# Gated cross-attention and a mixture of experts on one core: routing in two groups of batches, scatters from on-chip rows into a table with room for every token, and a shared chunk inside the drain

## The chip, the cores and the metric

One Trainium2 chip, one core. The metric is the device time of one execution in microseconds. The kernel before takes 646.04 us (median of 3 runs, 645.99 to 648.94).

## What is computed

16 batches of 112 rows with 256 channels go through gated cross-attention against 375 context rows per batch, then through a feed-forward layer with one shared expert and 8 special ones, of which each row takes its best two. Biases are left out here.

```python
x = x + tanh(g_xattn) * cross_attention(layernorm(x), ctx)     # 16 heads of 16; softmax over the 112 queries
n = layernorm(x)
routing = softmax(n @ router_w.T)                              # 8 experts
sel_w, sel_idx = top_k(routing, 2); sel_w /= sel_w.sum()
shared = gelu(n @ shared_w1.T) @ shared_w2.T                   # 256 -> 1024 -> 256
x = x + tanh(g_ffn) * (shared + sum_k sel_w[k] * expert[sel_idx[k]](n))
```

All of it is float32.

## The kernel before, in words

Each engine has its own program, written out by hand; semaphores tie them together. `phase1` walks steps b = -1 to 18 on every engine; in step b an engine does its share of batch b and of the neighbours (batch b+1's projections, batch b-1's last values, the second normalisation of batches b-2 and b-3).

**Attention.** Per batch there are three context tiles of 125 rows. For each one PE computes `scores` (L380) into PSUM banks 0 to 3, DVE takes maxima and subtracts (L790 to L794), ACT takes exponentials (`exps`, L649, L653), POOL folds sums and scales V (L1005, L996), and PE computes `values` (L394). `scores` of a tile waits for the exponentials of the tile before, since both use the same banks. After the third tile ACT copies the output (`copy_oT`, L672) and PE projects it (`project_o`, L455). DVE adds the residual (L817) and takes the variance (L821 to L826), POOL normalises (`normalise_x2`, L1017, L1021), PE transposes (`turn_xn2`, L414), ACT copies to `xn2T` (`copy_xn2T`, L662). Steps 16 to 18, in which no new batch starts, are called the drain here. SP loads the context two batches ahead, a piece of the experts' second weights in each step, and stores each normalised batch to `xn2_d` in HBM (L302). In step 3 it issues one DMA that zeroes the row table `slots_d`, 35 tiles of 128 rows (L289).

**Routing.** PE computes the logits of all batches (L464, 8 columns each) in bits between attention work, the last with batch 15. Then DVE goes through one chain of some 35 small operations over all 16 batches: logits, ACT's exponential (L707), best two experts and one-hot `hits` (L889), on PE a running count per expert (`ranks`, L553, L555), and from it each row's slot (`slot_i`, L909) and each tile's expert (`tile_e`, L914). The table is dense: expert e's rows begin at the first free tile after those of expert e-1, so no slot is known before all are counted.

**Scatter.** SP brings `xn2_d` back, batch by batch, into four staging tiles (L309), and POOL sends each batch twice to `slots_d` with an indirect DMA (L1059, 32 in all), once for each chosen expert.

**Shared expert, first half.** Meanwhile PE works on shared chunks 0 to 3 of 224 rows (two batches): `shared_hidden` (L533) into banks 0 to 3, ACT's gelu (L716), `shared_out` (L544) into banks 4 and 5, DVE's `shared_add` (L923). The order is hidden 0, ranks, hidden 1, out 0, out 1, hidden 2, hidden 3, out 2, out 3.

**Tiles.** 35 tiles: SP loads 128 rows of `slots_d` (`load_rows`, L327) and the expert's first weights (1 MB, `load_w1`, L336); PE transposes (`turn_rows`, L572), computes hidden (L581) and result (L594); ACT copies (L725) and takes the gelu; DVE adds the bias (L933); SP stores to `y_d`. At the end POOL gathers the two results of each row (L1065, 32 indirect DMAs) while PE does shared chunks 4 to 7, and DVE combines.

ScalarE's table of functions is loaded by ACT_TABLE_LOAD where the compiler finds that the next function needs another one.

## Time and profile before

| | |
|---|---|
| median of 3 runs | 646.04 us |
| the profiled execution | 646.75 us |
| its span, first to last instruction | 644.8 us |
| between the two | 1.95 us |
| PE busy | 605.9 us (94%) |
| DVE, ACT, POOL busy | 275.7, 330.0, 242.6 us |
| mean granted TensorE clock | 0.978 of 2.4 GHz |
| moved by DMA | 85.13 MB |

Times in the views are microseconds from the span's start, unless marked ns. PE is TensorE's matmuls, PEld its weight loads, DVE VectorE, ACT ScalarE, POOL GpSimd, SP the engine that issues most DMAs, SPq its queue. A float32 matmul of the program shows as two in the trace. An idle time with an arrow names what ended it.

### The profile page before, as it was taken

To read this page: it belongs to the slowest core of one execution; us is meant where nothing else is said; L and a number is where in the kernel's file an instruction comes from. 1 tells how busy PE (TensorE), PEld (TensorE's weight loads), DVE (VectorE), ACT (ScalarE), POOL (GpSimd) and SP (SyncE) were. 2 spreads that over 40 slices of the span, in tenths; PEclk is the share of its full clock that TensorE was granted. 3 is DMA by queue.
4 is the path that set the end of the run, shared out by engine and by line. 5 is a ranking of instruction groups with operands and counts; after the bars stand their busy time and mean duration, and the time that the engine had idled before them with its cause. 6 is when DMAs were issued, how large, how long until landed. Compare 5 with 4: busy or idle time off the path is not lost.

```text
span 644.8 us, 15502 instructions
## 1 busy us (share of the span) xinstructions
PE 605.9 (94%) x5223; PEld 505.2 (78%) x5224; DVE 275.7 (43%) x547; ACT 330.0 (51%) x1313; POOL 242.6 (38%) x331
## 2 busy tenths in 40 slices
PE   3788999999999998799979999999999999999997
PEld 2556666666666667698869999999999999998895
DVE  1899999999999997341000000000000000000072
ACT  2588889989999987141214443333333443332130
POOL 3456877777677775327710000000000000002771
PEclk9999999999999998699979999999999999999999
DMA  8423841211111110257536545554555545521351
GB/s 219 125 82 141 266 157 53 83 52 49 49 49 50 50 30 11 63 165 234 170 142 229 172 167 191 195 176 165 175 207 177 172 167 195 192 99 46 94 166 55
DMA packets 40309, 85.13 MB, mean 132 GB/s; under 512 B 5365, under 2 KB 26562, under 8 KB 35650
## 3 DMA queue, kind: packets, MB, share of 16 engines
q1 hardware_dynamic: 36384, 76.76, 36.1%
q0 software_dynamic: 3072, 7.34, 3.7%
q8 instruction: 30, 0.49, 0.3%
q10 hardware_dynamic: 802, 0.36, 0.2%
q14 instruction: 21, 0.17, 0.1%
HBM read 67.93 MB, written 16.52 MB: 131 GB/s over the span
## 4 chain that ended last, share of the span: by engine, by line
PE 44%; POOL 10%; issue 4%; DMA 2%; DVE 1%; POOLq 0%; ACT 0%; DVEq 0%; ACTq 0%; SPq 0%
PE bank L581 20%; PE bank L594 19%; POOL slots_d L1059 5%; POOL W L1065 5%; PE bank L572 1%; PE bank L533 1%; PE bank L544 1%; PE bank L464 1%; DMA slots_d<-work,slot_i 1%; PE bank L394 0%; DMA W<-y_d,slot_i 0%; POOL work L1021 0%; DMA work<-slots_d 0%; PE bank L455 0%; DMA y_d<-work 0%
## 5 line engine op out<-in xcount | busy, mean ns | idle before, releaser
L649 ACT ACTIVATE W<-bank,work 125x112 f32<-125x112 f32 x384 | 129.6, 362 | 34.1 <-DVE work L790 34.1
L1065 POOL DMA_INDIRECT W<-y_d,slot_i x32 | 31.3, 977 | 274.8 <-DMA y_d<-work 265.4
L581 PE MATMUL bank<-work,W 128*128 128x128 f32 x1120 | 133.1, 278 | 0.0
L581 PEld LDWEIGHTS bank<-work,W 128*128 128x128 f32 x1120 | 130.3, 195 | 0.1
L594 PE MATMUL bank<-W,work 128*128 x560 | 126.5, 379 | 0.0
L933 DVE TENSOR_TENSOR work<-bank,b_s 128x256 f32<-128x256 f32 x35 | 14.9, 425 | 246.7 <-PE bank L594 246.7
L733 ACT ACTIVATE work<-bank,b_s 128x128 f32<-128x128 f32 x280 | 79.8, 368 | 76.3 <-PE bank L581 76.3
L594 PEld LDWEIGHTS bank<-W,work 128*128 128x128 f32 x560 | 103.8, 190 | 12.7
L649 ACT ACTIVATION_READ_ACCUMULATOR W<-bank,work 125x1 f32 x384 | 82.6, 215 | 0.0
L725 ACT ACTIVATE work<-bank 128x256 f32<-128x256 f32 x35 | 13.5, 384 | 99.4 <-PE bank L572 99.4
L996 POOL TENSOR_TENSOR W<-W,work 125x128 f32<-125x128 f32 x96 | 37.0, 406 | 67.1 <-DVE work L804 67.1
L380 PE MATMUL bank<-W 32*125 32x224 f32 x768 | 49.8, 373 | 10.9 <-ACT W L649 9.8
L423 PE MATMUL bank<-W 128*128 128x375 f32 x128 | 49.2, 507 | 9.6 <-DMA W<-in_wkv 9.3
L790 DVE TENSOR_REDUCE work<-bank 125x4 f32<-125x448 f32 x96 | 55.1, 616 | 6.7 <-PE bank L380 6.6
L544 PE MATMUL bank<-WS,work 128*112 128x256 f32 x256 | 56.2, 379 | 0.3 <-DVE xall L923 0.3
L1005 POOL TENSOR_TENSOR W<-W 125x448 f32<-125x448 f32 x48 | 54.3, 1132 | 4.7 <-ACT W L653 4.7
L716 ACT ACTIVATE work<-bank,small 128x224 f32<-128x224 f32 x64 | 25.1, 444 | 58.1 <-PE bank L533 58.1
L430 PE MATMUL bank<-W 128*125 128x256 f32 x192 | 49.8, 396 | 4.0 <-DVE work L817 4.0
L544 PEld LDWEIGHTS bank<-WS,work 128*112 128x112 f32 x256 | 45.2, 177 | 10.3 <-DVE xall L923 0.7
L794 DVE TENSOR_TENSOR W<-bank,work 125x896 f32<-125x896 f32 x48 | 52.4, 1092 | 1.7
L533 PE MATMUL bank<-xn2T,WS 128*128 128x224 f32 (+1 forms) x256 | 51.8, 364 | 1.0 <-DVE work L933 1.0
L380 PEld LDWEIGHTS bank<-W 32*125 32x125 f32 x768 | 33.0, 181 | 24.7 <-ACT W L649 17.3
(98 smaller groups left out, 716.1 us busy)
## 6 DMA issues: line engine op xcount, KB each, us to landing
W<-in_w SPq DMA_DIRECT2D x35, 1024.0 KB, 4.8
W<-in_w SPq DMA_DIRECT2D x32, 256.0 KB, 3.7
W<-in_ctxT SPq DMA_DIRECT2D x16, 375.0 KB, 3.1
slots_d<-W SPq DMA_DIRECT2D x1, 4480.0 KB, 18.1
work<-slots_d SPq DMA_DIRECT2D x35, 128.0 KB, 2.0
y_d<-work SPq DMA_DIRECT2D x35, 128.0 KB, 1.7
WS<-in_ws SPq DMA_DIRECT2D x4, 512.0 KB, 5.1
xall<-in_x SPq DMA_DIRECT2D x4, 448.0 KB, 14.1
```

The source lines that it names most:

```text
L380: last = mm(S[:, r, g * HR * TQ:(g + 1) * HR * TQ], kT[b % 2][rows, g, kt * KR:(kt + 1) * KR], qbd[b % 2][rows, g, :, :], start=True, stop ...
L430: last = mm(at[0:KR, (kt - tiles[0]) * E:(kt - tiles[0] + 1) * E], ctx_s[b % 2][:, c, kt * KR:(kt + 1) * KR], wkv_s[:, c, E:2 * E], start= ...
L533: last = mm(bank[:, f // 2, (f % 2) * CH:(f % 2 + 1) * CH], WS[:, c * FF + f * P:c * FF + (f + 1) * P], xn2T[:, c, bass.ds(n * CH, CH)], s ...
L544: last = mm(HTp[0:TQ, k, 0:E], hTs[par][:, f, k * TQ:(k + 1) * TQ], WS[:, W1N + f * E:W1N + (f + 1) * E], start=(f == 0), stop=(f == FC - 1))
L581: last = mm(Hp[par][:, f // 4, (f % 4) * P:(f % 4 + 1) * P], W1[par][:, c * FF + f * P:c * FF + (f + 1) * P], xT[par][:, c, :], start=(c = ...
L594: last = mm(Yp[par][:, 0:E], hTe[par][:, f, :], W2[:, bass.ds(e, 1), f * E:(f + 1) * E].rearrange("p a n -> p (a n)"), start=(f == 0), sto ...
L649: last = nc.scalar.activation(prob[n % PRING][:, h, :], S[:, h // 4, (h % 4) * TQ:(h % 4 + 1) * TQ], ACT.Exp, bias=mx[n % 2][:, h:h + 1], ...
L733: last = nc.scalar.activation(hTe[par][:, f, :], Hp[par][:, f // 4, (f % 4) * P:(f % 4 + 1) * P], ACT.Gelu_apprx_tanh, bias=b1_s[:, bass.d ...
L790: nc.vector.tensor_reduce(m[:, r, :], heads[:, r, :, :], AX.X, ALU.max, negate=True).then_inc(maxa_done, 1)
L794: nc.vector.tensor_tensor(prob[n % PRING][:, HA:H, :].rearrange("k (r h) q -> k r h q", r=2), heads[:, 2:4, :, :], m[:, 2:4, :].unsqueeze( ...
L1005: nc.gpsimd.tensor_tensor(half, prob[n % PRING][:, HA:H, 0:TQ // 2], prob[n % PRING][:, HA:H, TQ // 2:TQ], ALU.add).then_inc(half_done, 1)
L1065: nc.gpsimd.indirect_dma_start(out=yg[b][k], out_offset=None, in_=y_d, in_offset=bass.IndirectOffsetOnAxis(ap=slot_i[:, b, k:k + 1], axis= ...
```

## The change

- The row table `slots_d` gets room for all 14 tiles of rows (16 x 112 / 128, `CAP`) for every expert, and one tile of zeros: 113 tiles. A row's slot is its expert's base (a constant, `room`) plus its rank. A slot so needs only the counts of the batches ahead of it. `y_d` stays dense; so there are `slot_i` for the scatter, `slot_y` for the gather, and `tile_r`, the place of each of the 35 tiles in the table, which SP reads ahead of every row load.
- Zeroing is done in ten DMAs, one in each of steps 4 to 13, after that step's context and weight loads.
- Routing is done in two groups: batches 0 to 11 and 12 to 15. PE computes the logits of the first group in one row in step 15, ahead of `scores(15, 1)`.
- The normalised rows stay on chip (`xn2`, one tile for all batches) and are scattered from there; `xn2_d`, its stores, the staging loads and their waits are gone. POOL scatters the first group (24 DMAs) as soon as `slots_ready` says so, then the second (8).
- Shared chunk 0 moves into the drain; ACT does its gelus there and then loads the table for the exponential again.
- The 16 last pieces of weights are issued in one row after `project_o(15)`.

The two engines on which the prediction rests, as the program issues its instructions. First TensorE, from the end of attention, before (L464 logits, L455 project_o, L394 values, L414 turn_xn2, L533 shared_hidden):

```order
L464 MATMUL bank<-small,xn2T 112x8 x12
L455 MATMUL bank<-W 112x256 x2
L394 MATMUL bank<-W 32x112 x16
L414 MATMUL bank<-cst,work 128x112 x2
L464 MATMUL bank<-small,xn2T 112x8 x2
L394 MATMUL bank<-W 32x112 x16
...
L414 MATMUL bank<-cst,work 128x112 x2
L464 MATMUL bank<-small,xn2T 112x8 x2
L533 MATMUL bank<-xn2T,WS 128x224 x16
```

and the same place in the changed kernel, from project_o(14) (L450 project_o, L389 values, L409 turn_xn2, L470 shared_hidden, L479 half a shared_out, L460 logits, L492 and L494 ranks, L375 scores further up):

```order
L450 MATMUL bank<-W 112x256 x2
L389 MATMUL bank<-W 32x112 x16
L409 MATMUL bank<-cst,xn 128x112 x2
L470 MATMUL bank<-xn2T,WS 128x224 x8
L389 MATMUL bank<-W 32x112 x16
L470 MATMUL bank<-xn2T,WS 128x224 x8
L450 MATMUL bank<-W 112x256 x2
L409 MATMUL bank<-cst,xn 128x112 x2
L479 MATMUL bank<-WS,work 112x256 x8
L460 MATMUL bank<-small,xn2T 112x8 x6
L492 MATMUL bank<-work 112x96
```

Chunk 0 now stands around `values(15, 2)` and ahead of the first group's ranks; before, it stood behind all logits.

Second ScalarE, from the last exponentials of attention, before (L672 copy_oT, L662 copy_xn2T, L707 the routing exponential, L716 shared gelu):

```order
L649 ACTIVATE W,work<-bank,work 125x112 x8
L653 ACTIVATE W<-W 125x896
L662 ACTIVATE xn2T<-bank 128x2x112
L672 ACTIVATE W<-bank 128x224
L662 ACTIVATE xn2T<-bank 128x2x112 x2
L707 ACTIVATE work<-work 112x128
L716 ACT_TABLE_LOAD
L716 ACTIVATE work<-bank,small 128x224 x32
```

and in the changed kernel (L731 the routing exponential, L674 copy_xn2T, L684 copy_oT, L725 shared gelu, L740 a one-column exponential that brings its table back):

```order
L731 ACTIVATE work<-work 112x96
L674 ACTIVATE xn2T<-bank 128x2x112
L684 ACTIVATE W<-bank 128x224
L725 ACT_TABLE_LOAD
L725 ACTIVATE work<-bank,small 128x224 x8
L740 ACT_TABLE_LOAD
L740 ACTIVATE small<-small 112x1
L674 ACTIVATE xn2T<-bank 128x2x112 x2
L731 ACTIVATE work<-work 112x32
L725 ACT_TABLE_LOAD
L725 ACTIVATE work<-bank,small 128x224 x24
```

There are three table loads where there was one, and the copies of the last two batches stand behind chunk 0's gelus.

The diff, cut to what is spoken of:

```diff
-SLOTS = TILES * P
+CAP = B * TQ // P
+ROWS = NE * CAP + 1
+BA = 12
+ZERO = 4
...
+        xn2 = sb("xn2", [TQ, B, E])
...
+            pieces_of_slots = [(k * ROWS // 10, (k + 1) * ROWS // 10) for k in range(10)]
...
-                if has(b - 2):
-                    sp.wait_ge(xn2_ready, b - 1)
-                    sp.dma_start(xn2_d[b - 2], xn2[b % 2]).then_inc(xn2_stored[b % 2], 16)
+                if ZERO <= b < ZERO + len(pieces_of_slots):
+                    zero_slots(b - ZERO)
...
-            for k in range(2):
-                sp.wait_ge(xn2_stored[k], 16 * (B // 2 - 1))
-            for b in range(4):
-                stage_rows(b)
             sp.wait_ge(op_ps, B)
-            sp.wait_ge(slots_zeroed, 16)
-            for k in range(16, 26):
+            for k in range(16, 32):
                 sp.dma_start(pieces[:, k, :], w2[k]).then_inc(w_in, 16)
...
             def load_rows(i, par):
-                sp.dma_start(xg[par], slots_d[bass.ds(i * P, P), :]).then_inc(xg_in[par], 16)
+                r = nc.sync.value_load(tile_r[0:1, bass.ds(i, 1)], min_val=0, max_val=ROWS - 1)
+                sp.dma_start(xg[par], slots_d[bass.ds(r * P, P), :]).then_inc(xg_in[par], 16)
...
# TensorE
+                if b == B - 1:
+                    for k in range(BA):
+                        logits(k)
                 if has(b):
                     scores(b, 1)
...
+            def drain(b):
+                turn_xn2(b - 3)
+                if b == B:
+                    pe.wait_ge(ws_in, 64)
+                    pe.wait_ge(expa_done, PAIRS)
+                    pe.wait_ge(sub_done, PAIRS)
+                    shared_hidden(0, range(0, 4))
+                    values(B - 1, 2)
+                    shared_hidden(0, range(4, FC))
+                    project_o(B - 1)
+                if b == B + 1:
+                    pe.wait_ge(hTs_sb, FC)
+                    pe.wait_ge(oT_ready, B)
+                    shared_out_half(0, 0, 0)
+                    pe.wait_ge(xn2T_sb, B - 1)
+                    for k in range(BA, B - 1):
+                        logits(k)
+                    ranks(0)
+                if b == B + 2:
+                    logits(B - 1)
+
             phase1(step)
...
+            pe.wait_ge(x2_ready, B)
+            shared_out_half(0, 0, 1)
             shared_hidden(1)
+            pe.wait_ge(slots_ready, 1)
+            ranks(1)
+            shared_hidden(2)
+            shared_out(1, 1)
+            shared_out(2, 0)
+            shared_hidden(3)
+            shared_out(3, 1)
...
# ScalarE
+            def first_gelu():
+                act.wait_ge(v_sb, 2 * B)
...
+                shared_gelu(0, 0)
+                nc.scalar.activation(warm, mhalf, ACT.Exp)
+
+            phase1(step)
+            route_exp(1)
...
# VectorE
+                if b == 3:
+                    rank_operands()
...
+                if b == B:
+                    route_choice(0)
...
+                if b == B - 1:
+                    route_logits(0)
                 if has(b - 1):
                     residual(b - 1)
...
             phase1(step)
+            route_slots(0)
+            route_logits(1)
+            route_choice(1)
+            route_slots(1)
+            route_tiles()
+            route_results()
...
# GpSimd
+            pool.wait_ge(slots_zeroed, 16 * 10)
+            for k, (first, last) in enumerate(GROUPS):
+                pool.wait_ge(slots_ready, k + 1)
+                for b in range(first, last):
+                    for j in range(TOP):
+                        nc.gpsimd.indirect_dma_start(out=slots_d, out_offset=bass.IndirectOffsetOnAxis(ap=slot_i[:, b, j:j + 1], axis=0),
+                                                     in_=xn2[:, b, :], in_offset=None).then_inc(scattered, 16)
```

In step 16 `route_choice(0)` stands between `variance(14)` and `residual(15)` on VectorE; `shared_add(0)` to `shared_add(3)` stand behind `route_results`. `shared_out(n)` waits on TensorE for `shared_done` of chunk n-1 as before.

## Rows read from the trace of the kernel before

**Rows 1.** Chain that ended last, in order of time, around the first expert tile
```profile
285.25 1.20 POOL slots_d L1059
...
324.12 4.16 DMA slots_d<-work,slot_i
328.37 1.91 DMA work<-slots_d
...
332.34 5.88 PE bank L581 x32
338.44 3.57 PE bank L581 x32
```

**Rows 2.** Timeline of PE: start, us, engine, line, shapes, count, idle before
```profile
244.81 1.04 PE L380 MATMUL bank<-W 32*125 32x224 f32 x16 [1.04 <-ACT W L649]
...
247.38 2.53 PE L464 MATMUL bank<-small,xn2T 128*112 128x8 f32 x24
...
258.98 1.72 PE L394 MATMUL bank<-W 125*32 125x112 f32 x32
...
263.97 1.79 PE L455 MATMUL bank<-W 128*112 128x256 f32 x4 [0.48 <-ACT W L672]
...
271.02 8.56 PE L533 MATMUL bank<-xn2T,WS 128*128 128x224 f32 x32
...
279.47 0.95 PE L555 MATMUL bank<-work 112*112 112x128 bf16 x16
280.28 6.30 PE L533 MATMUL bank<-xn2T,WS 128*128 128x224 f32 x32
286.42 13.98 PE L544 MATMUL bank<-WS,work 128*112 128x256 f32 x64
...
330.37 0.66 PE L572 MATMUL bank<-cst,work 128*128 128x128 f32 x2 [4.06 <-DMA work<-slots_d]
```

**Rows 3.** Stretches of 2 us: length, busy PE PEld DVE ACT POOL (x instructions), PEclk, DMA share, GB/s
```profile
250.00:252.00 2.00, 1.62 (x43) 1.30 (x47) 1.74 (x6) 0.85 (x4) 1.77 (x3) 0.93 0.00 0
254.00:256.00 2.00, 2.00 (x12) 2.00 (x12) 1.00 (x3) 1.29 (x5) 0.74 (x3) 0.50 0.20 57
264.00:266.00 2.00, 2.00 (x9) 1.62 (x10) 0.20 (x1) 0.00 (x0) 0.03 (x1) 0.66 0.20 57
```

**Rows 4.** Timeline of POOL: scaling V for values(15, 1)
```profile
255.26 0.77 POOL L996 TENSOR_TENSOR W<-W,work 125x128 f32<-125x128 f32 x2 [1.33 <-DVE work L804]
```

**Rows 5.** Timeline of ACT: the table load, and the last pair of chunk 1's gelus
```profile
274.46 1.28 ACT L716 ACT_TABLE_LOAD   x1 [1.90 <-PE bank L533]
...
286.62 0.79 ACT L716 ACTIVATE work<-bank,small 128x224 f32<-128x224 f32 x2 [0.73 <-PE bank L533]
```

**Rows 6.** Timeline of DVE: links of the routing chain, and the first shared_add
```profile
272.66 0.29 DVE L875 TENSOR_REDUCE work<-work 112x16 f32<-112x128 f32 x1
...
277.16 0.29 DVE L889 TENSOR_TENSOR work<-work 112x128 bf16<-112x128 f32 x1
...
281.66 0.17 DVE L903 TENSOR_TENSOR work<-work 112x8 f32<-112x8 f32 x1
...
284.34 0.40 DVE L913 TENSOR_REDUCE work<-work 1x35 f32<-1x245 f32 x1
...
290.07 0.48 DVE L923 SCALAR_TENSOR_TENSOR xall<-bank,small,xall 112x256 f32<-112x256 f32 x1 [5.13 <-PE bank L544]
```

**Rows 7.** DMA issues, KB each, median us from issue to landing
```profile
slots_d<-W SPq DMA_DIRECT2D x1, 4480.0 KB, 18.1
...
slots_d<-work,slot_i POOLq DMA_INDIRECT x32, 3.1
```

**Rows 8.** Timeline of SP's queue: the context loads of steps 3, 4 and 5
```profile
67.39 0.33 SPq L295 DMA_DIRECT2D W<-in_ctxT  x1
...
81.96 0.88 SPq L295 DMA_DIRECT2D W<-in_ctxT  x1
...
96.88 0.33 SPq L295 DMA_DIRECT2D W<-in_ctxT  x1
```

More of the change, by code:

```diff
@@ L137, in build @@
         xn = [early.take(TQ, E) for _ in range(2)]
-        xn2 = [early.take(TQ, E) for _ in range(2)]
-        x2 = [early.take(TQ, E) for _ in range(2)]
         xnT = early.take(P, EC, TQ)
@@ L142, in build @@
         bob = early.take(TQ, E)
+        st1, mv1 = early.take(TQ, B, 6), early.take(TQ, B, 2)
+        ve1, rstd1 = early.take(TQ, B), early.take(TQ, B)
+        assert early.at <= FC * CH
+        early.at = FC * CH
+        x2 = [early.take(TQ, E) for _ in range(2)]
         b2b = early.take(TQ, E)
@@ L200, in build @@
         XTp, Yp = bank[:, 6, :], [bank[:, 7, :], bank[:, 5, :]]
-        LG = J[2][0:TQ, 0:B * NE]
+        GROUPS = ((0, BA), (BA, B))
+        LG = [J[2][0:TQ, 0:BA * NE], J[1][0:TQ, 2 * P:2 * P + (B - BA) * NE]]
+        RANKS = [J[2][0:TQ, k * 2 * P:k * 2 * P + (last - first + 1) * NE] for k, (first, last) in enumerate(GROUPS)]
         cst_in, gates_in, small_in = sem("cst_in"), sem("gates_in"), sem("small_in")
@@ L501, in step @@
                     project_q(nxt)
-                if b == B - 1:
-                    for k in range(6):
-                        logits(k)
                 if has(b):
@@ L539, in shared_out @@
-            def shared_out(n, par):
-                pe.wait_ge(hTs_sb, FC * n + FC)
-                for k in range(2):
-                    wait(pe, shared_done, 2 * n - 1 + k)
-                    for f in range(FC):
-                        last = mm(HTp[0:TQ, k, 0:E], hTs[par][:, f, k * TQ:(k + 1) * TQ],
-                                  WS[:, W1N + f * E:W1N + (f + 1) * E], start=(f == 0), stop=(f == FC - 1))
-                    last.then_inc(l2s_ps, 1)
-            pe.wait_ge(ws_in, 64)
@@ L559, in _ @@
-            shared_hidden(0)
-            ranks()
-            shared_hidden(1)
-            for par in range(2):
-                shared_out(par, par)
-            for par in range(2):
-                shared_hidden(2 + par)
-            for par in range(2):
-                shared_out(2 + par, par)
+            def drain(b):
[18 more added lines that the diff above has]
+                    logits(B - 1)
@@ L826, in variance, with link, shape @@
                 nc.vector.tensor_scalar(ve2, mv2[:, 1:2], EPS, None, ALU.add).then_inc(ve2_ready, 1)
+            steps = [0]
+            def link(ins):
+                steps[0] += 1
+                ins.then_inc(rt, 1)
+                dve.wait_ge(rt, steps[0])
+            def shape(k):
+                first, last = GROUPS[k]
+                n = last - first
+                part = lambda v: v[:, first:last, :]
+                return first, n, part, lambda v: v.unsqueeze(2).to_broadcast([TQ, n, NE])
```

284 lines of the change are left out of this document (151 added, 133 removed).

## The prediction

> **What bounds the kernel now.** I read the chain of waits first. Into the expert tiles it runs through POOL: 32 scatters from 285.25, one every 1.247 us (the last starts at 324.12, so (324.12 - 285.25) / 31, less 0.26 for the longer first one), then 4.16 us until the last lands, 1.91 for the first rows, and PE at 330.37 [rows 1]. The timeline of PE shows how near a second bound is: PE's shared chunks end at 330.37 - 4.06 = 326.3 [rows 2]. So only 4.1 us can be had from the scatters alone; for more, PE's own work ahead of the tiles must end sooner. From 330.37 on PE sets the pace and the change leaves the tiles and the end as they are. What counts is when the tiles start, and at which clock. The stretches of 2 us show the clock: 0.93 at 250 to 252 (it fell near 251.7), 0.50 at 254 to 256, and 0.66 at 264 to 266 (it came back near 265.4) [rows 3]. The first hidden layer of the tiles takes 5.88 us, the next 3.57 [rows 1]: the clock had fallen in the wait ahead of them.
>
> **Attention, part by part.** The stores and staging loads of the normalised rows go. No row has PE waiting for them during attention: nothing gained there. Zeroing grows from 35 to 113 tiles, 14.5 MB. At 4480 KB in 18.1 us [rows 7] a tenth takes 5.8 us, and context loads come 14.6 to 14.9 us apart [rows 8], so none queues behind a piece. Before, the step in which the one DMA ran took 81.96 - 67.39 = 14.57, the next 14.92 [rows 8]. Bounds: nothing, and 0.35 for each 35 tiles, 1.1 us. VectorE gets two operations in step 3, about 0.4. I take 0.5 us together. Below nothing is possible, for the stores are gone, but no row shows one that cost anything.
>
> **The drain on PE.** `turn_xn2(12)` is done at 244.81 - 1.04 = 243.8. All twelve logits of group 0 now come there: 24 trace matmuls took 2.53 [rows 2], so 48 take 5.1. `scores(15, 1)` starts at 248.8, 4.0 later; on it hang the maxima, the exponentials, `scores(15, 2)` and the rest of batch 15. In exchange the logits ahead of `project_o(14)` are gone, so that nothing else holds these back. V is scaled for `values(15, 1)` by 255.26 + 0.77 = 256.0 [rows 4]; plus 4.0, plus 0.8 for `scores(15, 2)` at the low clock (between nothing and its own 1.04), is 260.9.
>
> From there I add, with the clock low until 265.4 as before. `values(15, 1)` 1.7 and the transposes 0.6: 263.2. Half of hidden 0: 16 trace matmuls at 0.39 low, 0.20 full (8.56 for 32 with half the time low, 6.30 all at full [rows 2]): 4.2, 267.4. `values(15, 2)` 1.0, second half 3.1, `project_o` 1.1 (1.79 was low): 272.6. Beside it ScalarE copies the output at 268.5 (0.4), loads the gelu table (1.28), does 8 gelus at 0.395 [rows 5]: 273.3. Half a `shared_out` is 13.98 / 4 = 3.5: 276.8. Three logits 1.3 with their waits, ranks 0.7 (13 of the 17 matmuls of 0.95): 278.8. VectorE's choice for group 0 is long done: it can begin near 263, and 15 links at 0.3 us ((277.16 - 272.66) / 14 = 0.32 for 128 columns [rows 6], here 96) end by 268. Its slots take 8 links, 2.3: 281.1. The first scatter starts at **281.4**, 3.9 sooner than now.
>
> The exponential's table comes back in 1.28 after the gelus, at 274.6, and the copy of batch 14 after it: before PE is through with 276.8, so it is hidden. The third load lies in hidden 1. With a slower ScalarE both would be on the path.
>
> The Trainium skill, ScalarE: Activation LUTs, "What ACT_TABLE_LOAD costs", speaks against this: a switch of sets is a load of about 1.28 us plus a drain of about 1.38, so functions should be grouped by set. In the trace the first gelu follows the load at once, with nothing of such a drain visible; by the page's figure the start of the tiles would be an estimated 1.4 us later.
>
> **Scatters.** The same 32 at 1.247: the last starts at 281.4 + 0.26 + 38.7 = 320.3. The last one now took 4.16 to land, beside 2 MB of first expert weights; the median is 3.1 [rows 7], and in the changed kernel these weights are loaded some 20 us earlier. Between 3.1 and 4.16, and then 2.1 for rows and hand-overs, tiles could start at 325.5 to 326.6. Sixteen weight pieces (4 MB) are issued from 272.6 and need some 18 us at the zeroing's rate, so they are in time.
>
> **PE after the ranks.** Transposes, copy and logits of batch 15: 1.4, 280.2. Half a `shared_out` 3.5, hidden 1 6.2, the ranks of group 1 0.3: 290.2. Hidden 2: 296.4. Here comes **a new wait**. `shared_out(1)` needs `shared_add(0)`, which stands on VectorE behind everything that follows the second ranks: 8 links for slots, 13 for the tiles' tables (4 of them at 0.43, for 245 columns on one row take 0.40), 9 for `slot_y` (4 with 128 columns at 0.32); the others at 0.2 to 0.22 [rows 6]. That is 7.7, with the add of 0.48 298.6: PE waits 2.2 us. Then outs 1 and 2 (14.0), hidden 3 (6.2), and a second new wait: out 3 now follows its own hidden layer, and needs the last pair of gelus (0.79 and a hand-over, 0.9). Out 3 (7.0) ends at 326.7, its add at 327.3, and the tiles start at **327.4**, just after the scatters allow.
>
> **The sum.** The start moves from 330.4 to 327.4: -3.0. PE is idle 0.7 ahead of it, not 4.1, so the clock stays: 5.88 - 3.57 = 2.3, and 0.5 on the transposes: -2.8. SP reads a register more per tile, with most of a tile's 7.25 us (3.57 and its result) free. Attention +0.5. Together -5.3: 646.75 - 5.3 = 641.45 on the profiled execution. That one stands 0.7 above the median of the runs, so I predict **640.8**.
>
> **Rivals.**
> (a) *The low clock in the drain lasts longer.* For it: the logits alone held PE busy for 2.00 of 2.00 us at 254 to 256 and the clock was 0.50 [rows 3], and there are still such bits and idle gaps. If it stays low up to 272, the second half of hidden 0 and what surrounds it take 3.2 more, all on PE's path: 644.0. Against: hidden 0's wide matmuls now come 8 us sooner.
> (b) *The drain runs at full clock.* Then the batch 15 chain is 0.8 shorter and PE's pieces some 2.5; PE would be done at 324 and the scatters, begun 3 sooner, allow 323: 637.5. Rows 3 speak against, with PE busy and the clock at half. The Trainium skill, TensorE: Matmul & The Clock Gate, "What's actually happening", says that the gate follows how busy PE has lately been, which would make this more likely, since PE is busy all through the logits; the trace disagrees as far as busy time is meant.
> (c) *The gap stays.* A scatter lands late, as the 3.1 is a median, or the tables are late; tiles start at 329 after a wait in which the clock falls again: 646.0 - 1.4 + 0.5 = 645.1.
> (d) *Slower: zeroing takes the queue.* In step 5, right behind the big DMA, SP needed 0.88 to issue a context load, not 0.33 [rows 8]. If descriptors of each tenth hold back context, weights or the engines' own instruction loads by 1.3 us or more in each of ten steps, attention grows by 13: 640.8 + 13 = 654. It decides from 0.85 a step: ten steps then add the 8.5 us between my forecast and 649.3, which is 0.5% slower than before. Against: the step beside the big DMA was not longer at all, and a tenth has ended 9 us before the next load.
> (e) *It doesn't do what it says.* Should PE's order keep `ranks(0)` behind so much that the scatters start no sooner than 285, the tiles start at 329.5 to 330.4: within (c).
>
> **How the numbers follow.** A measurement of this kernel can tell about 0.5% from no change, 3.2 us, so faster means below 642.8. Forecast 0.52; (a) 0.17; (b) 0.12; (c) and (e) 0.12; (d) 0.07. The forecast's own range is 639 to 643: 0.5 for attention, 1 for the landing, 1 for the links, 1 for low pieces. Faster: 0.49 of the forecast's 0.52, (b)'s 0.12, little of (a): 0.62. Slower is (d), 0.07. The rest, 0.31, is the same. The range of 8 in 10 takes in the forecast, (b) down to 637.2, (a) and (c) up to 645.4.
>
> **What would show it.** Right: the first scatter at 280 to 283; PE's timeline with a wait of 2 us for VectorE ahead of `shared_out(1)` and one of near 1 for ScalarE ahead of out 3; chunks ending at 325 to 328; less than 1.5 us between them and the first transpose, and a first hidden layer of 3.6; in the chain of waits PE, not POOL, ahead of the tiles. Wrong: PE's clock low beyond 266 (a), full all through (b), a wait for a DMA ahead of the tiles and 5.9 for the first hidden layer (c), steps of more than 15 us between 82 and 230 (d). It would also be wrong if `scores(15, 1)` came much later than 249, since all else is hung on it.

## The result and the profile after

| | before | after |
|---|---|---|
| median of the runs, us | 647.48 (645.99 to 648.94, 4 runs) | 638.2 (636.49 to 643.1, 4 runs) |
| ratio after / before, 95% interval | | 0.9868 (0.9827 to 0.9909) |
| profiled execution, us | 646.75, span 644.8 | 637.9, span 636.3 |
| mean granted TensorE clock in it | 0.978 | 0.991 |
| start of the tiles on PE, us | 330.37 | 324.49 |
| from there to the end of the span, us | 314.43 | 311.81 |

In this series the change made the kernel 1.3% faster. Of the 8.5 us between the two spans, 5.9 are the earlier start of the tiles and 2.6 lie behind it. Run again later in twelve executions, the same kernel gave a median of 640.61 (636.38 to 643.95) and a ratio of 0.991 (0.9878 to 0.9942), so 0.9%. Its times lie in two groups of six, 636.4 to 639.3 at a mean granted clock of 0.986 to 0.991 and 641.9 to 644.0 at 0.980 to 0.984, and the profiled 637.9 is one of the lower. The median of twelve is the mean of the two times at the gap, 639.27 and 641.94. All ratios here leave out executions more than 1.5% above the fastest of their kernel: 646.38 us in e6, 647.93 and 701.52 us in e9.

The chain of waits of the changed kernel around the first expert tile (start, us, what) answers to [rows 1]:

```profile
316.66 7.17 PE bank L479 x32
323.86 0.49 DVE xall L1000
324.49 0.42 PE bank L584 x2
...
325.96 3.57 PE bank L593 x32
```

No scatter stands in it. The tiles start 0.67 us after the end of the last shared chunk (the idle time in PE's row below), and the first hidden layer takes 3.57 us, not 5.88. The timeline of PE (columns as in [rows 2]) shows the drain. L409 is `turn_xn2`, L460 logits, L375 scores, L389 values, L470 and L479 the shared chunks' hidden and out, L584 and L593 the first tile:

```profile
244.49 0.41 PE L409 MATMUL bank<-cst,xn 112*128 112x112 f32 x2
244.73 4.80 PE L460 MATMUL bank<-small,xn2T 128*112 128x8 f32 x48
249.46 1.80 PE L375 MATMUL bank<-W 32*125 32x224 f32 x16
...
261.31 0.97 PE L389 MATMUL bank<-W 125*32 125x112 f32 x32 [1.15 <-POOL W L1073]
262.21 0.41 PE L409 MATMUL bank<-cst,xn 112*128 112x112 f32 x2
262.46 3.21 PE L470 MATMUL bank<-xn2T,WS 128*128 128x224 f32 x16
...
271.18 3.71 PE L479 MATMUL bank<-WS,work 128*112 128x256 f32 x16 [0.33 <-ACT work L725]
...
277.75 3.69 PE L479 MATMUL bank<-WS,work 128*112 128x256 f32 x16
...
295.70 14.04 PE L479 MATMUL bank<-WS,work 128*112 128x256 f32 x64 [1.83 <-DVE xall L1000]
...
316.66 7.16 PE L479 MATMUL bank<-WS,work 128*112 128x256 f32 x32 [0.88 <-ACT work L725]
324.49 0.41 PE L584 MATMUL bank<-cst,work 128*128 128x128 f32 x2 [0.67 <-DVE xall L1000]
```

Both new waits are there, 1.83 us for VectorE and 0.88 for ScalarE, and the order of the pieces is the one that the prediction went through. The two timelines of POOL and of SP's queue tell what the other bound was:

```profile
279.67 1.20 POOL L1134 DMA_INDIRECT slots_d<-xn,slot_i  x1 [4.79 <-DVE slot_i L923]
...
318.61 0.94 POOL L1134 DMA_INDIRECT slots_d<-xn,slot_i  x1 [0.31 <-issue]
```

```profile
321.90 4.10 SPq L323 DMA_DIRECT2D work<-slots_d  x3
```

The last scatter starts at 318.61; SP asks for the first rows at 321.90, and such a load lands in 2.0 us (the page's median), at 323.9. So the scatters would have allowed a start only 0.6 us sooner: two bounds lie that close. The scatters themselves follow each other as before, (318.61 - 279.67 - 0.26) / 31 = 1.25 us apart; what the rows kept on chip add to the gain, no run tests. The stretches of 2 us (columns as in [rows 3]) show the clock:

```profile
248.00:250.00 2.00, 2.00 (x24) 1.97 (x27) 0.00 (x0) 0.00 (x0) 0.55 (x1) 0.89 0.00 0
250.00:252.00 2.00, 2.00 (x36) 1.44 (x32) 0.69 (x2) 0.00 (x0) 0.00 (x0) 0.50 0.00 0
252.00:254.00 2.00, 0.91 (x20) 0.51 (x12) 1.97 (x3) 1.97 (x12) 0.00 (x0) 0.75 0.00 0
254.00:256.00 2.00, 1.04 (x16) 0.69 (x16) 1.84 (x6) 1.91 (x8) 0.37 (x2) 1.00 0.04 8
256.00:258.00 2.00, 1.34 (x32) 1.35 (x32) 2.00 (x4) 1.23 (x7) 2.00 (x4) 0.60 0.00 0
258.00:260.00 2.00, 2.00 (x13) 1.07 (x4) 1.88 (x4) 2.00 (x11) 1.24 (x2) 0.55 0.00 0
260.00:262.00 2.00, 0.85 (x30) 0.72 (x32) 1.22 (x5) 0.69 (x2) 1.62 (x3) 1.00 0.00 0
```

Each mean gives the time at half clock in its 2 us, twice what is missing to 1: 0.4, 2.0, 1.0, 0, 1.6, 1.8, 0. That is 6.8 us at 1.2 GHz in two pieces, over by 260, against the 13.7 us from 251.7 to 265.4 that the prediction took over from before. Before had a second low piece behind that one (means of 0.60 and 0.55 in the two stretches of 4 us from 268 to 276), in which hidden 0 began [rows 2]; here there is none.

ScalarE's timeline has the table loads and the eight gelus between them:

```profile
267.01 1.28 ACT L725 ACT_TABLE_LOAD   x1
268.31 2.82 ACT L725 ACTIVATE work<-bank,small 128x224 f32<-128x224 f32 x8
271.14 1.28 ACT L740 ACT_TABLE_LOAD   x1
272.44 0.20 ACT L740 ACTIVATE small<-small 112x1 f32<-112x1 f32 x1
```

There are two table switches, one on either side of the gelus, each 1.28 us, each with its next function 0.02 us behind it. The second is hidden behind PE's 3.71 us of `shared_out`.

### The profile page after: what moved, and what is told of

Read it like the earlier page. It is cut to its first block, busy times and chain, and to the rows that moved or that the text cites. A ratio compares the mean times of both kernels' runs of the same rounds, so it can differ in the third digit from the quotient of the medians.

```text
span 636.3 us, 15659 instructions
## 1 busy us (share of the span) xinstructions
PE 599.6 (94%) x5224; PEld 498.3 (78%) x5225; DVE 283.2 (45%) x590; ACT 333.0 (52%) x1317; POOL 243.0 (38%) x331
## 4 chain that ended last, share of the span: by engine, by line
PE 49%; POOL 5%; issue 2%; DVE 2%; ACT 1%; DMA 1%; POOLq 0%; DVEq 0%; ACTq 0%
PE bank L593 20%; PE bank L606 19%; PE bank L479 6%; POOL W L1141 5%; PE bank L470 2%; PE bank L584 1%; ACT work L725 1%; DMA W<-y_d,slot_y 0%; DVE xall L1000 0%; PE bank L389 0%; DMA y_d<-work 0%; PE bank L460 0%; ACT L725 0%; POOLq L73 0%; PE bank L494 0%
## 5 line engine op out<-in xcount | busy, mean ns | idle before, releaser
L1141 POOL DMA_INDIRECT W<-y_d,slot_y x32 | 31.2, 976 | 271.6 <-DMA y_d<-work 262.2
L593 PE MATMUL bank<-work,W 128*128 128x128 f32 x1120 | 130.8, 275 | 0.0
L593 PEld LDWEIGHTS bank<-work,W 128*128 128x128 f32 x1120 | 127.9, 192 | 0.1
L375 PE MATMUL bank<-W 32*125 32x224 f32 x768 | 51.4, 382 | 11.3 <-ACT W L661 11.3
L479 PE MATMUL bank<-WS,work 128*112 128x256 f32 x256 | 56.8, 381 | 3.3 <-DVE xall L1000 2.1
L418 PE MATMUL bank<-W 128*128 128x375 f32 x128 | 50.5, 518 | 9.7 <-DMA W<-in_wkv 9.3
L479 PEld LDWEIGHTS bank<-WS,work 128*112 128x112 f32 x256 | 44.9, 177 | 14.0 <-ACT work L725 3.9
L725 ACT ACTIVATE work<-bank,small 128x224 f32<-128x224 f32 x64 | 24.7, 447 | 56.0 <-PE bank L470 56.0
L375 PEld LDWEIGHTS bank<-W 32*125 32x125 f32 x768 | 34.0, 186 | 25.3 <-ACT W L661 19.1
L389 PEld LDWEIGHTS bank<-W 125*32 125x32 f32 x1536 | 36.4, 112 | 21.0 <-issue 21.0
```

The costliest lines, as they stand in the source:

```text
L375: last = mm(S[:, r, g * HR * TQ:(g + 1) * HR * TQ], kT[b % 2][rows, g, kt * KR:(kt + 1) * KR], qbd[b % 2][rows, g, :, :], start=True, stop ...
L418: last = mm(J[2 - 2 * g][:, 0:TK], wkv_s[:, c, g * P:(g + 1) * P], ctx_s[b % 2][:, c, :], start=(c == 0), stop=(c == EC - 1))
L479: last = mm(HTp[0:TQ, k, 0:E], hTs[par][:, f, k * TQ:(k + 1) * TQ], WS[:, W1N + f * E:W1N + (f + 1) * E], start=(f == 0), stop=(f == FC - 1))
L593: last = mm(Hp[par][:, f // 4, (f % 4) * P:(f % 4 + 1) * P], W1[par][:, c * FF + f * P:c * FF + (f + 1) * P], xT[par][:, c, :], start=(c = ...
L1141: nc.gpsimd.indirect_dma_start(out=yg[b][k], out_offset=None, in_=y_d, in_offset=bass.IndirectOffsetOnAxis(ap=slot_y[:, b, k:k + 1], axis= ...
```

## The experiments

One distance serves for most of them: from PE's transposes of batch 12 (`turn_xn2(12)`, point A, just ahead of the logits) to the start of the tiles. It leaves out the attention steps before A and the tiles, so that only the end of attention, the drain and the chunks are in it. Between lies point B, the start of the second half of `shared_out(0)`. The prediction has it at 280.2, 36.9 behind A, and the tiles 84.1 behind A. All from the timelines of PE, one profiled execution each:

| kernel | A | B - A | tiles - B | tiles - A |
|---|---|---|---|---|
| before | 243.35 | | | 87.0 |
| after | 244.49 | 33.3 | 46.7 | 80.0 |
| after_again | 244.14 | 33.7 | 46.9 | 80.6 |
| e1_fill (kernel before) | 244.43 | | | 87.1 |
| e2_wait_all | 242.45 | 33.3 | 56.7 | 90.0 |
| e3_chunk_out | 243.87 | | | 92.5 |
| e4_no_waits | 244.67 | 37.7 | 46.2 | 83.9 |
| e5_both | 244.66 | 37.7 | 43.6 | 81.3 |
| e6_ranks_first | 244.41 | 36.0 | 46.8 | 82.7 |
| e7_zero_at_once | 264.91 | 33.6 | 46.9 | 80.4 |
| e8_zero_twice | 244.01 | 33.3 | 48.6 | 81.9 |
| e9_logits_split | 242.87 | 32.1 | 48.4 | 80.5 |
| e10_all | 243.34 | 32.2 | 43.6 | 75.7 |
| e11_wide_logits | 243.02 | 36.2 | 48.3 | 84.6 |

From A to B, e2, e4, e7, e8, after and after_again issue the same instructions in the same order on PE: 33.3, 37.7, 33.6, 33.3, 33.3 and 33.7 us. So every edit is read beside this spread. Behind B the runs without an edit there agree better, 46.7 to 46.9, but for e8, e9 and e11, in which the clock fell once more.

### e1_fill: the clock in the gap, in the kernel before

```diff
             pe.wait_ge(w_in, 16 * 32)
-            pe.wait_ge(xg_in[0], 16)
             pe.wait_ge(hTs_sb, 4 * FC)
+            for f in range(11):
+                mm(bank[:, 0, 0:CH], WS[:, (f % 8) * P:(f % 8 + 1) * P], xn2T[:, 0, 0:CH], start=True, stop=True)
+            pe.wait_ge(xg_in[0], 16)
```

> The kernel before, with 11 more matmuls (224 columns, 22 in the trace, some 4.3 us at the full clock) on PE into a bank that nobody reads, between the end of the shared chunks and the wait for the first rows. They lie in the gap of 4.1 us. Theory: the clock fell in that gap and cost 2.8 us on the first tile, so the filled gap gives it back: first hidden layer 3.6 instead of 5.9, time 2 to 2.8 us below the kernel before. Rival: the clock's state after the gap is chance or the load of the tiles themselves; then nothing changes, or the filler's own tail adds up to 0.5.

Measured: 644.93 us median (641.21 to 647.63, 12 runs), ratio 0.996 (0.9934 to 0.9986). PE's timeline of this kernel:

```profile
327.40 4.33 PE L602 MATMUL bank<-xn2T,WS 128*128 128x224 f32 x22
331.57 0.38 PE L572 MATMUL bank<-cst,work 128*128 128x128 f32 x2
```

Work whose result is thrown away fills the gap, the transposes take 0.38 and not 0.66 [rows 2], and from the tiles' start to the end it is 643.1 - 331.57 = 311.5 us, 2.9 less than before. The ratio's 2.6 us (by its interval 0.9 to 4.3) is nearly that. So the term "clock kept" is shown by itself: a wait of 4 us cost another 2.9 behind it.

### e2_wait_all: all scatters wait for the second group's slots

```diff
             for k, (first, last) in enumerate(GROUPS):
-                pool.wait_ge(slots_ready, k + 1)
+                pool.wait_ge(slots_ready, 2)
```

> The changed kernel, with both groups of scatters waiting for the slots of the second group. Slots of the first are ready at 278.7, of the second at 289.3. Theory (two bounds near each other, 0.6 us apart): the scatters end 10.1 later and set the start of the tiles, 324.5 + 10.1 - 0.6 = 334.0, after a gap of some 10 us in which the clock falls (2.7 more): 12 above the changed kernel, so some 3 above the kernel before. Rival (PE's work ahead of the tiles is all that counts): no change.

Measured: 650.94 us median (648.81 to 657.26, 6 runs), ratio 1.01 (1.0059 to 1.0142). First scatter 288.26, last 327.11; then on PE:

```profile
332.46 0.66 PE L584 MATMUL bank<-cst,work 128*128 128x128 f32 x2 [10.82 <-DMA work<-slots_d]
...
334.22 6.34 PE L593 MATMUL bank<-work,W 128*128 128x128 f32 x32
```

The scatters begin when group 1's slots are ready, and PE, whose chunks end near 321.6 as they would, waits 10.8 us; then the clock is low again. A to the tiles is 10.0 longer than after. Routing still runs in two groups here; what is undone is that the first 24 scatters start on the first group's slots. Without that the rest of the change makes the kernel slower than before: the slots of all sixteen batches again end the chain, and they now come later in the order (first scatter 288.26, before 285.25).

### e3_chunk_out: chunk 0 taken out of the drain

```diff
                 if b == B:
-                    shared_hidden(0, range(0, 4))
                     values(B - 1, 2)
-                    shared_hidden(0, range(4, FC))
                     project_o(B - 1)
                 if b == B + 1:
-                    shared_out_half(0, 0, 0)
...
             phase1(step)
+            shared_hidden(0)
             pe.wait_ge(x2_ready, B)
+            shared_out_half(0, 0, 0)
             shared_out_half(0, 0, 1)
```

(With it go the waits of these calls; `first_gelu` and the exponential that loads the table again move too.)

> The changed kernel, with shared chunk 0 whole behind the logits and ranks of the drain, and no reload of the exponential's table. Routing and scatters start some 5 us earlier (about 274.5). Theory: PE's path is the bound, so the start moves by what is no longer hidden in the drain's waits, 8 to 10 us later: some 8 to 12 above the changed kernel, about the kernel before. Rival (the scatters are what was gained): 3 to 5 below the changed kernel.

Measured: 649.17 us median (646.65 to 652.04, 12 runs), ratio 1.0041 (1.0017 to 1.0064). The first scatter comes sooner, at 276.43, but PE is late:

```profile
277.34 7.95 PE L470 MATMUL bank<-xn2T,WS 128*128 128x224 f32 x32
...
336.34 0.41 PE L583 MATMUL bank<-cst,work 128*128 128x128 f32 x2 [0.67 <-DVE xall L997]
```

In the profile after, the hidden layer of chunk 0 and the first half of its out, 3.21 + 3.29 + 3.71 = 10.2 us, were done ahead of the last batch's transposes; here they stand behind them on PE's path, and A to the tiles is 12.5 us longer. Some of that is clock: this execution's logits took 6.79 us (4.80 after) and its hidden 0 7.95 (some 6.2 at full clock). e2 and e3 together are the answer to what the change is made of: with either half missing the kernel is slower than before, by 0.4 and 1.0%, for the other bound then decides.

### e6_ranks_first: the scatters sooner, PE unchanged

```diff
                     pe.wait_ge(oT_ready, B)
+                    ranks(0)
                     shared_out_half(0, 0, 0)
...
                         logits(k)
-                    ranks(0)
```

> The changed kernel, with the ranks of group 0 ahead of the first half of shared_out(0) on PE. The hits are ready at 268.9, the ranks now wait on PE until 275.8. The first scatter then starts near 275.0, 4.7 sooner. Theory (PE's work ahead of the tiles is the bound by 0.6 us): the start of the tiles stays within 0.3 of the changed kernel, for PE does the same work; no change in time beyond the drain's clock. Rival (the scatters are the bound): 3 to 4 less.

Measured: 638.98 us median (635.58 to 646.38, 6 runs), ratio 0.9854 (0.9821 to 0.9888). POOL's first scatter, then PE's B and the start of the tiles:

```profile
277.72 1.20 POOL L1134 DMA_INDIRECT slots_d<-xn,slot_i  x1 [0.19 <-issue]
```

```profile
280.38 3.69 PE L479 MATMUL bank<-WS,work 128*112 128x256 f32 x16
...
327.13 0.41 PE L584 MATMUL bank<-cst,work 128*128 128x128 f32 x2 [0.67 <-DVE xall L1000]
```

Against B, the first scatter is at 277.72 - 280.38 = -2.7 us, after the change at 279.67 - 277.75 = +1.9: 4.6 sooner. The tiles are 46.8 behind B (46.7 after). POOL is not the bound once the groups are there. The times leave a small gain open: the ratio's interval overlaps that of after_again (0.9878 to 0.9942) and ends just below that of e8 (0.9892 to 0.9947), which ran beside it.

### e4_no_waits: the two new waits removed

```diff
             shared_out(1, 1)
-            shared_out(2, 0)
             shared_hidden(3)
+            shared_out(2, 0)
...
             route_tiles()
-            route_results()
...
-            for n in range(4):
+            shared_add(0)
+            route_results()
+            for n in range(1, 4):
```

> The changed kernel without its two new waits: shared_add(0) ahead of route_results on DVE, and hidden 3 ahead of out 2 on PE. PE loses waits of 1.8 and 0.9, 2.7 together. Theory (scatters are a second bound 0.6 below): PE's chunks end 2.7 sooner, but the rows are there only at 323.9, so 0.6 is gained, with a gap of some 2 us before the tiles; PE then waits for the first rows. Rival (PE alone is the bound): 2.7 below the changed kernel.

Measured: 640.81 us median (636.85 to 644.29, 9 runs), ratio 0.9906 (0.9872 to 0.9941).

```profile
244.91 6.92 PE L460 MATMUL bank<-small,xn2T 128*112 128x8 f32 x48
...
328.57 0.41 PE L584 MATMUL bank<-cst,work 128*128 128x128 f32 x2 [3.27 <-DMA work<-slots_d]
...
330.08 4.92 PE L593 MATMUL bank<-work,W 128*128 128x128 f32 x32
```

Both waits are gone and the chunks end 3.2 us sooner against B, but the tiles only 0.6 (46.2 against 46.7): the scatters hold them, just as the 0.6 between the bounds says, and in the new gap of 3.27 the clock falls again (4.92 for the hidden layer). The first row shows something else: in this execution the clock fell inside the logits, 48 matmuls in 6.92 us and not 4.80, and the drain was 4.5 us longer than in the profile after. The order of instructions is, up to B, the change's own. Is it rival (a)? The clock was low from 247.2 to 267.7 but for 3.4 us around a wait (means of 0.90, 0.50, 0.50, 0.50, 0.89 and 0.57 in the stretches of 4 us from 244 to 268): beyond the 266 that the prediction named as (a)'s sign, but short of (a)'s 272. B is 37.7 behind A, 0.9 more than forecast, where (a) adds 3.2. So it lies nearer to the forecast's own drain.

### e5_both: e6 and e4 together

The edits of both.

> The changed kernel without its two new waits and with the ranks of group 0 first, logits as in the changed kernel. Theory: the two waits gave 0.6 because the rows were the second bound; with the scatters 4.6 sooner the whole 2.7 comes out, tiles 77.3 us behind turn_xn2(12), 2.7 below the changed kernel in executions with the same clock. Rival (something else holds the first rows): no more than 1.

Measured: 637.76 us median (632.5 to 640.82, 6 runs), ratio 0.9862 (0.9817 to 0.9908).

```profile
298.34 7.07 PE L479 MATMUL bank<-WS,work 128*112 128x256 f32 x32
...
325.95 0.41 PE L584 MATMUL bank<-cst,work 128*128 128x128 f32 x2 [0.67 <-DVE xall L999]
```

With the scatters out of the way the waits come out whole: 43.6 us from B to the tiles, 3.2 less than after. The drain was at low clock in this execution too (B - A 37.7), which hides it in the one profile; the medians do not separate the kernel from the change. The profiled execution of e4 had the same 37.7 us from A to B: it took 643.37 us, that of e5 639.33.

### e8_zero_twice: twice the zeroing

```diff
-                sp.dma_start(slots_d.rearrange("(t p) e -> p t e", p=P)[:, first:last, :],
-                             zeros.unsqueeze(1).to_broadcast([P, last - first, E])).then_inc(slots_zeroed, 16)
+                for table in (slots_d, spare_d):
+                    sp.dma_start(table.rearrange("(t p) e -> p t e", p=P)[:, first:last, :],
+                                 zeros.unsqueeze(1).to_broadcast([P, last - first, E])).then_inc(slots_zeroed, 16)
...
-            pool.wait_ge(slots_zeroed, 16 * 10)
+            pool.wait_ge(slots_zeroed, 16 * 20)
```

> The changed kernel, with each of the ten zeroing pieces written twice, the second time into a spare table that nobody reads: 29 MB in place of 14.5. Theory (zeroing lies beside attention and costs nothing, steps stay at 14.57): one piece lands in 7.3, two in about 13, still within a step; steps of 14.6, no change in time or up to 1. Rival (zeroing holds back context loads and costs something already once): steps longer by 0.3 or more, 3 us or more above the changed kernel.

Measured: 640.38 us median (638.72 to 643.99, 9 runs), ratio 0.992 (0.9892 to 0.9947). The context loads on SP's queue, with 29 MB of zeros between them:

```profile
82.96 0.33 SPq L309 DMA_DIRECT2D W<-in_ctxT  x1
...
97.53 0.34 SPq L309 DMA_DIRECT2D W<-in_ctxT  x1
```

They are 14.57 us apart (so is the next one), the length of the step in [rows 8] before any zeroing stood behind it, and in the changed kernel they are 14.57 apart as well (83.46, 98.03, 112.60). The two halves of a doubled piece land in 7.4 and 11.0 us (medians), within the step. Zeroing in pieces costs nothing, even doubled. (The tiles are 81.9 behind A since the clock fell once more, behind the wait ahead of `shared_out(1)`: the pieces that took 14.04 after took 15.72, with a mean clock of 0.60 at 297 to 301.) The step of 14.92 [rows 8] stands beside the one DMA of 4480 KB, with a slow issue of the context load (0.88 us), and e1, which has that DMA too, shows both again (97.94 - 83.01 = 14.93, issue 1.18). No profile of the pieces has either. So the one DMA most likely cost 0.35 us, once, and the pieces save it.

### e7_zero_at_once: the same bytes in one DMA

```diff
             def zero_slots(k):
-                first, last = pieces_of_slots[k]
+                if k:
+                    return
+                first, last = 0, ROWS
...
-            pool.wait_ge(slots_zeroed, 16 * 10)
+            pool.wait_ge(slots_zeroed, 16)
```

> The changed kernel, with the 113 tiles zeroed by one DMA in step 4 instead of ten. It lasts 113 / 35 x 18.1 = 58 us, and the context loads of steps 5 to 8 queue behind it. Theory (zeroing costs nothing only because each piece ends before the next context load): PE waits for the context of batch 7, loaded in step 5, some 30 to 40 us longer in attention. Rival (the queues share the DMA engines fairly, so one large DMA does not hold back small ones): no change, at most 2.

Measured: 658.71 us median (656.9 to 662.39, 4 runs), ratio 1.0215 (1.0168 to 1.0262). SP's queue, and then the DMA issue from the page (KB, us to landing):

```profile
97.56 27.08 SPq L309 DMA_DIRECT2D W<-in_ctxT  x1
```

```profile
slots_d<-W SPq DMA_DIRECT2D x1, 14464.0 KB, 45.8
```

SP took 27.08 us to issue one context load behind the big DMA, and PE then waited once for the context:

```profile
PE bank L420 <- DMA W<-in_ctxT: 18.2, 1, 18.2
```

By the medians the kernel is 18 us slower than after_again, run beside it, and point A comes 20.4 us later than in the profile after. That is less than expected; the DMA took 45.8 us where I had scaled to 58. So rival (d)'s mechanism is real, and cutting the table into ten pieces is what keeps it away.

### e9_logits_split: the logits in three lots of 2, 6 and 4

```diff
                 if b == B - 1:
-                    for k in range(BA):
+                    for k in range(2):
                         logits(k)
...
                     project_q(nxt)
+                if b == B - 1:
+                    for k in range(2, 8):
+                        logits(k)
...
                     values(b, 0)
+                if b == B - 1:
+                    for k in range(8, BA):
+                        logits(k)
```

> The changed kernel, with the 12 logits of group 0 spread over three places of step 15: 2 ahead of scores(15, 1), 6 ahead of scores(15, 2), 4 behind values(15, 0). VectorE takes them up only after the last maxima, so they need not come first. Theory: the 48 matmuls in one row held batch 15 back by 4.0, and with it the ranks, the scatters and PE's whole path; start of the tiles 3.5 to 4 sooner, time 3.5 to 4 below the changed kernel in executions with the same clock in the drain. Rival: the logits' time is only moved and project_o(14) behind them takes the gain back; less than 1.

Measured: 637.53 us median (636.32 to 701.52, 6 runs), ratio 0.9847 (0.9813 to 0.9882) from the four executions of 636.32 to 638.33.

```profile
243.12 0.86 PE L460 MATMUL bank<-small,xn2T 128*112 128x8 f32 x8
244.32 1.04 PE L375 MATMUL bank<-W 32*125 32x224 f32 x16 [0.34 <-ACT W L667]
...
255.71 1.72 PE L389 MATMUL bank<-W 125*32 125x112 f32 x32 [1.34 <-POOL W L1079]
...
257.79 5.11 PE L470 MATMUL bank<-xn2T,WS 128*128 128x224 f32 x16
...
274.98 5.37 PE L479 MATMUL bank<-WS,work 128*112 128x256 f32 x16
```

Batch 15 starts 1.45 us behind A and no longer 4.97, and `values(15, 1)` 12.8 behind it instead of 16.8. These 4.0 us were won as meant, and then lost: against after's 0.97, 0.41, 3.21 and 3.69 for the same four pieces they took 1.72, 0.64, 5.11 and 5.37, 4.6 us more, wholly or in part at the lower clock. A to the tiles is 80.5, so the expectation failed in this profile. In the times it is open: the four lie below the lower group of e8, run beside it with the change's order (638.7 to 639.7), but in the profile its A is 1.1 us earlier than e8's, which is the chance difference in the attention's start told below.

### e11_wide_logits: the same number of matmuls, four times the columns

```diff
-                    for c in range(EC):
+                if k == 0:
+                    for c in range(EC):
+                        last = mm(WIDE[:, b, :, :], xn2T[:, c, b * TQ:(b + 1) * TQ], rw_s[:, c, :].unsqueeze(1).to_broadcast([P, 4, NE]),
+                                  start=(c == 0), stop=(c == EC - 1), skip_group_check=True)
...
```

> The changed kernel, with the logits of group 0 computed with four copies of the 8 columns side by side (32 columns, the same 48 weight loads); DVE reads the first copy. A matmul of 8 columns takes 0.105 where one of 128 takes 0.11, so the time of the 48 stays near 5 us. Theory (narrow matmuls keep PE busy, but the clock falls in them): the clock stays at 1.0 through the logits and falls later or for less; tiles start 1 to 3 sooner behind turn_xn2(12). Rival (the waits for the exponentials behind the logits bring the clock down, whatever the logits' width): 0.5 at 250 to 258 as in the changed kernel, no change.

Measured: 639.32 us median (635.72 to 641.07, 6 runs), ratio 0.9892 (0.9855 to 0.9929). PE's timeline, then stretches of 4 us:

```profile
243.27 4.82 PE L462 MATMUL bank<-small,xn2T 128*112 128x32 f32 x48
248.01 1.04 PE L376 MATMUL bank<-W 32*125 32x224 f32 x16
...
261.96 5.22 PE L478 MATMUL bank<-xn2T,WS 128*128 128x224 f32 x16
```

```profile
248.00:252.00 4.00, 1.96 (x49) 1.42 (x48) 2.85 (x4) 2.16 (x13) 0.00 (x0) 1.00 0.00 0
252.00:256.00 4.00, 3.31 (x49) 2.53 (x49) 3.17 (x9) 2.38 (x10) 2.46 (x5) 0.57 0.02 4
...
260.00:264.00 4.00, 4.00 (x40) 3.49 (x40) 2.71 (x10) 0.36 (x1) 3.31 (x6) 0.50 0.01 2
```

48 matmuls of 32 columns take as long as 48 of 8 (4.82 and 4.80). The scores behind them took 1.04, which in after took 1.80; but the clock then fell in the waits that follow, and hidden 0 paid for it. The first half of the theory fits, but the gain did not come. With one profile of each, and the spread from A to B above, what sets the time of the fall is not settled.

### e10_all: e9, e6 and e4 together

The edits of the three.

> The changed kernel with all of these edits: logits split, ranks of group 0 first, shared_add(0) ahead of route_results, hidden 3 ahead of out 2. Theory: PE's path is 4.0 (logits) and 2.7 (waits) shorter, the scatters start 8 sooner, so that PE stays the bound: tiles at 317.5 to 318, time 6 to 7 below the changed kernel, some 15 below the kernel before. Rival: the pieces overlap and a scatter or a weight piece lands late; 3 to 5 below.

Measured: 633.96 us median (632.43 to 636.85, 6 runs), ratio 0.981 (0.9781 to 0.9838), the fastest kernel of the study. e8, run beside it with the change's order of work, had 640.38: 6.4 us more, as expected, and the two ratios' intervals lie apart.

```profile
319.06 0.41 PE L590 MATMUL bank<-cst,work 128*128 128x128 f32 x2 [0.67 <-DVE xall L1005]
```

A to the tiles is 75.7, 4.3 less than after: 1.1 up to B and 3.2 behind it. From the edits I had expected 6.7; this execution's clock was low for 10.2 us from 249.4 on (means of 0.67, 0.50 and 0.55 in the stretches of 4 us from 248 to 260), against 6.8 after. That the missing 2.4 are this is likely, not shown: PE was busy in all 12 us of these stretches, so that every low piece was paid for.

### after_again: the changed kernel once more

> The changed kernel itself once more, with more executions, so that the edits of it stand beside it on one chip. Theory: 0.987 of the kernel before as first measured, with executions spread from 636 to 643 by how long the clock is low in the drain; in the profile the start of the tiles lies 80.0 us behind turn_xn2(12) where the clock is low for about 7 us, and 3 to 5 later where it is low for longer. Rival: the spread comes from attention or the tiles; the distance stays at 80.

Measured: 640.61 us median, ratio 0.991, as told above. The drain took 80.6 from A to the tiles, and the new waits, scatters and first hidden layer are those of the profile after. Its median is 2.4 us above the first one with a larger number of runs. The expectation of a spread came true (636.38 to 643.95); whether its upper half is a longer low clock in the drain, this one profile of the lower group does not show. Its theory of 7 us low does not hold as worded: the clock was low for 10.2 us here (means of 0.70, 0.50 and 0.52 in the stretches of 4 us from 248 to 260), but PE was busy for only 2.04 of the 4 us from 252 on, and the drain was 0.4 us longer than after. The clock was back by 260 in both.

## Why the prediction was right, and what it mis-sized

The mechanism of the forecast came true; that the number did is in part luck. The first median was 2.6 us below 640.8, the longer series' 640.61 nearly on it. But of the sixteen executions none lies within 1 us of 640.8: they are 636.4 to 639.3 or 641.9 to 644.0, and the median of twelve fell between its two halves. In the profile the start of the tiles gained 5.9 us where 3.0 was forecast. By its own steps:

- **Order and waits: right.** PE's pieces, the wait for `shared_add(0)` (2.2 forecast, 1.83 found), the wait for the last gelus (0.9, 0.88), PE's idle time ahead of the tiles (0.7, 0.67) and the clock kept through it (2.8 forecast, 2.6 found; e1 shows the same term alone, 2.9).
- **Which bound ends last: right.** PE, with the scatters just below it: the forecast had 0.8 to 1.9 us between them, the trace has 0.6. e6 shows that earlier scatters give nothing behind B, e4 that earlier chunks give only that 0.6, e5 that both together give 3.2.
- **The low clock in the drain: mis-sized.** The step "with the clock low until 265.4 as before" took a stretch of before for a property of the order. In the profile after, the clock was back by 260: `values(15, 1)` took 0.97 (1.7 forecast), the transposes 0.4 (0.6) and half of hidden 0 3.2 (4.2). From A to B it is 33.3 us where the forecast has 36.9. Of these 3.6, 0.7 arise up to `values(15, 1)` (`scores(15, 1)` 4.97 behind A, 5.45 forecast), 2.5 from there to `shared_out(0)`, and 0.3 behind it; behind B there are 0.5 more. The term's true size is a spread: 33.3 to 37.7 us for one and the same order of instructions, with the forecast inside and near the upper end. In e4, at that end, the clock was back 23.0 us behind A (267.7 - 244.67), where the forecast has 22.1 (265.4 - 243.35). So the forecast describes an execution like e4's, and the result's profile is of the faster kind. That the upper group of the kernel's times is this, no profile of the changed kernel itself shows; only the lower mean clocks of that group speak for it.
- **Gelus: mis-sized by 0.3.** Eight took 2.82, that is 0.35 each; 0.395 is half of the 0.79 of a pair by itself [rows 5].
- **First scatter: right in its steps, 1.7 early.** The slots were ready 2.1 us after the ranks (2.3 forecast), but POOL began 0.95 behind the last of VectorE's slot operations where 0.3 was taken; with the earlier ranks it still came to 279.67, where 281.4 was forecast. So two of the signs that the prediction gave for being right are missed on the early side: 280 to 283 for this scatter, and 325 to 328 for the end of the chunks, which was 323.8.
- **Attention: wrong in its cause.** Zeroing in pieces costs nothing (e8), and the 0.35 us beside the one DMA of before is gone. (The slow issue of 0.88 us, which (d) puts in step 5, is in step 4 [rows 8].) The changed kernel's A is 1.1 us later than before's all the same. 1.5 us arise ahead of step 1, and 0.35 come back in step 4: `W<-in_ctxT` of step 1 is issued 17.9 us behind that of step 0, before 15.85. Over the profiles of all kernels here this distance is either 15.8 to 16.2 or 17.2 to 17.9, whatever the edit (e10 15.8, e9 16.0, after_again 17.8, e1, which is before but for the gap, 17.5); the clock at 24 to 28 us was 0.57 in the long one of after and 1.00 in before. So the forecast's +0.5 for attention was near the 1.1 by luck.
- **Rivals.** (a) did not occur as stated in any profile, though e4 and e5 come between the forecast and it. (b) did not occur as a whole, since the clock did fall. (c) occurs in e4, where the chunks end too early for the scatters. (d) was rightly given little for pieces, and is a loss of 18 us for one DMA (e7). (e) did not occur. The Trainium skill's drain of about 1.38 us at a switch of tables (ScalarE: Activation LUTs, "What ACT_TABLE_LOAD costs") shows at none of the loads here, where the next function starts 0.02 us behind. The Trainium skill's statement that the gate follows how busy PE has lately been (TensorE: Matmul & The Clock Gate, "What's actually happening") is not what the rows at 250 to 252 show if busy is what the trace counts, PE busy for 2.00 of 2.00 us at 0.50; the wide logits of e11 held the full clock in their one profile, and what counts as busy stays open.

What stays open: why the clock falls sooner in some executions of one program than in others, and whether narrow matmuls or waits bring the fall.

## What to carry to other kernels

When two chains end within a few microseconds of each other, price them both and change them together: with either half missing this change made the kernel slower, and of the two repairs of what was left, one alone gave 0.6 us behind B and the other nothing, both together 3.2. Fill an engine's wait ahead of a long phase with work that has to be done anyway, since the lower clock behind it costs too: here 2.9 us behind a wait of 4.1 (e1). Cut a large background DMA into pieces shorter than the distance between the loads that share its queue: pieces of 7 to 11 us between loads 14.57 apart cost nothing here. And before a number is called confirmed, read the time of every execution: a median can lie between two groups, where no execution is.

## What the hardware showed that I had not expected

- The same order of instructions took 33.3 to 37.7 us from A to B, with the clock back at full 15.3 us behind A in the one and 23.0 in the other, so an edit worth 2 us there can't be read from one profile.
- 14.5 MB from one SBUF tile in a single DMA took 45.8 us, 316 KB per us, where 4480 KB had taken 18.1, and it held the issue of the next DMA on its queue for 27.08 us.
- 48 matmuls of 32 columns took 4.82 us and of 8 columns 4.80, all at full clock: the columns were free there.
